# Spreading conv2's weights once, and running conv3 and y1 in quarters of the TensorE array, in a four-layer convolution chain

## What was changed

- conv2's weights: VectorE spreads them once, in fp32, into `w2bd` (three instructions in place of six); ScalarE rounds each block to `w2bd_h`, and VectorE subtracts to get `w2bd_l`. ScalarE's rounding of the packed weights and VectorE's subtraction on them go away.
- conv1: each half is made in two column pieces, which end in different PSUM banks; VectorE starts on the first piece when it is there.
- The residual `x` that is added by an identity matmul is done in two pieces, one before conv2 and one after conv2's first two row pieces. One dummy matmul (`keep_warm(WARM_CONV1, ...)`) goes away.
- conv3: each matmul takes 32 rows of the array in place of 64, so each (h, m) has rows of its own, and the column piece is the outer loop.
- y1: each (h, k) has 32 columns of the array of its own. The two k are no longer summed there; the gain, which contracts over the partitions, sums them. The low part of y1 goes to the other 64 partitions.
- `wd` times the gain moves from VectorE to ScalarE, and `wsum` is taken on two quarters of the partitions.
- y1's bias: the product with the mean is taken first, and one multiplication is left behind the power. `z_low(2)` moves ahead of the read of the average.
- `y1s` is no longer cleared.

```diff
--- before.py
+++ after.py
@@ -92,8 +92,6 @@
         bm4 = sb("bm4", [P, G])
         w1bd = sb("w1bd", [P, KT * 96])
         bm8s = sb("bm8s", [P, 8])
-        w2c_h = sb("w2c_h", [P, TAPS * OC], f32r)
-        w2c_l = sb("w2c_l", [P, TAPS * OC], f32r)
         w2bd_h = sb("w2bd_h", [P, 2, TAP, P], f32r)
         w2bd_l = sb("w2bd_l", [P, 2, TAP, P], f32r)
         w3bd = sb("w3bd", [P, C])
@@ -129,6 +127,7 @@
         y1s = sb("y1s", [P, 2, HALF], f32r)
         v0 = x_sb
         v = sb("v", [P, KT, N])
+        w2bd = v[:, 0, 0:2 * TAP * P].rearrange("p (b x o) -> p b x o", b=2, x=TAP)
         t2_h = sb("t2_h", [P, N], f32r)
         t2_l = sb("t2_l", [P, N], f32r)
         p2_h = sb("p2_h", [P, N], f32r)
@@ -201,7 +200,7 @@
             return ps[:, b:b + 2, :].rearrange("p b n -> p (b n)")
 
 
-        CONV1, CONV2, CONV3 = 0, 1, 2
+        CONV1, CONV2, CONV3 = (0, 7), 1, 2
         E_BANK, Y1_BANK, ZAVG_BANK = 6, 7, 6
         T2, P2, G2, GT = (0, 2), (1, 3), (4, 5), (2, 3)
         SCORE = (6, 0, 6, 0, 2, 0, 2, 0)
@@ -245,8 +244,8 @@
             sem(s) for s in ("pa_in", "pb_in", "w2t_in", "wz2_in", "w3t_in", "wz3_in"))
         mask_step, id_ready, bm_ready, bms_ready, const_ready = (
             sem(s) for s in ("mask_step", "id_ready", "bm_ready", "bms_ready", "const_ready"))
-        w1_zero, w1_ready, w2ch_ready, w2cl_ready, w2bdh_ready, w2bdl_ready, w3_ready = (
-            sem(s) for s in ("w1_zero", "w1_ready", "w2ch_ready", "w2cl_ready", "w2bdh_ready", "w2bdl_ready", "w3_ready"))
+        w1_zero, w1_ready, w2bd_ready, w2bdh_ready, w2bdl_ready, w3_ready = (
+            sem(s) for s in ("w1_zero", "w1_ready", "w2bd_ready", "w2bdh_ready", "w2bdl_ready", "w3_ready"))
         w2h_ready, w2l_ready, w3h_ready, w3l_ready = (sem(s) for s in ("w2h_ready", "w2l_ready", "w3h_ready", "w3l_ready"))
         zeros_ready, pad_zero, mcols_ready, mask_ready = sem("zeros_ready"), sem("pad_zero"), sem("mcols_ready"), sem("mask_ready")
         conv1_done, c1m_done, c1_done, c1h_ready, c1l_ready, c1h2_ready, c1l2_ready = (
@@ -316,7 +315,7 @@
             return ps[:, Z2 + n, 0:c.stop - c.start]
 
         GAIN_TILES = {2: 0, 3: 2, 4: 3}
-        N_CONST = 5 + ORDER + 1
+        N_CONST = 4 + ORDER + 1
 
         block = ctx.enter_context(nc.Block())
 
@@ -371,7 +370,6 @@
             nc.gpsimd.memset(yu_sum[:, 4:5], GN_EPS * C * N / P).then_inc(const_ready, 1)
             for o in range(ORDER + 1):
                 nc.gpsimd.memset(a2c[:, o:o + 1], ALPHA2[o]).then_inc(const_ready, 1)
-            nc.gpsimd.memset(as32(y1s[:, :, :]), 0.0).then_inc(const_ready, 1)
             pool.wait_ge(const_ready, N_CONST)
 
             pool.wait_ge(pb_in, 16)
@@ -466,13 +464,15 @@
             nc.scalar.activation(table_load[:, :], warm_w[:, 0:1], ACT.Exp)
 
             act.wait_ge(pa_in, 16)
-            nc.scalar.copy(w2c_h[:, :], w2c).then_inc(w2ch_ready, 1)
             nc.scalar.copy(m_cols[:, :].rearrange("p (c r) -> p c r", r=REP),
                            maskc.unsqueeze(2).broadcast_to([P, MC * MC, REP])).then_inc(mcols_ready, 1)
             act.wait_ge(mcols_ready, 1)
             nc.scalar.copy(m_full[:, :].rearrange("p (a r c) -> p a r c", a=MC, r=REP // 2),
                            m_cols[:, :].rearrange("p (a c) -> p a c", a=MC).unsqueeze(2).broadcast_to([P, MC, REP // 2, SIDE])
                            ).then_inc(mask_ready, 1)
+            for b, blocks in enumerate((2, 3)):
+                act.wait_ge(w2bd_ready, blocks)
+                nc.scalar.copy(w2bd_h[:, b], w2bd[:, b]).then_inc(w2bdh_ready, 1)
 
 
             def shifted(c, ready, count, done):
@@ -486,6 +486,8 @@
             shifted(c1_l, c1l_ready, 1, c1l2_ready)
             act.wait_ge(w3t_in, 16)
             nc.scalar.copy(w3_h[:, :, :], w3t_sb[:, :, :]).then_inc(w3h_ready, 1)
+            act.wait_ge(pb_in, 16)
+            nc.scalar.mul(ew[:, GAIN_COLS], wd, L1_GAIN).then_inc(wdg_ready, 1)
 
 
             def z_high(i):
@@ -514,7 +516,7 @@
             nc.scalar.activation(z_mv[:, 2:3], z_mv[:, 0:1], ACT.Square).then_inc(zq_done, 1)
             nc.scalar.activation(ew_lo[:, :], ew[:, :], ACT.Identity, scale=sel_l[:, 0:1]).then_inc(ewlo_ready, 1)
 
-            act.wait_ge(y1_done, 2)
+            act.wait_ge(y1_done, 2 * KT)
             act.wait_ge(y1b_done, 1)
             nc.scalar.activation(y1[:, :], bank(Y1_BANK), ACT.Identity, scale=z_rs[:, 0:1],
                                  bias=y1_b[:, 0:1]).then_inc(y1_ready, 1)
@@ -628,23 +630,24 @@
         def _(dve):
 
 
-            def expand(dst, src):
-                slots = as32(src).rearrange("p (s x o) -> p s x o", s=TAP, x=TAP)
+            def expand(src):
+                slots = src.rearrange("p (s x o) -> p s x o", s=TAP, x=TAP)
                 for b in range(2):
-                    yield nc.vector.tensor_tensor(
-                        dst[:, 0, :, rows(b)].rearrange("p x (g o) -> p x g o", g=G),
+                    nc.vector.tensor_tensor(
+                        w2bd[:, 0, :, rows(b)].rearrange("p x (g o) -> p x g o", g=G),
                         slots[:, b].unsqueeze(2).broadcast_to([P, TAP, G, OC]),
-                        bm4[:, :].unsqueeze(1).unsqueeze(3).broadcast_to([P, TAP, G, OC]), ALU.mult)
-                yield nc.vector.tensor_tensor(
-                    dst[:, 1].rearrange("p x (j o) -> p x j o", o=OC),
+                        bm4[:, :].unsqueeze(1).unsqueeze(3).broadcast_to([P, TAP, G, OC]), ALU.mult).then_inc(w2bd_ready, 1)
+                nc.vector.tensor_tensor(
+                    w2bd[:, 1].rearrange("p x (j o) -> p x j o", o=OC),
                     slots[:, 2].unsqueeze(2).broadcast_to([P, TAP, 2 * G, OC]),
-                    bm8s[:, :].unsqueeze(1).unsqueeze(3).broadcast_to([P, TAP, 2 * G, OC]), ALU.mult)
+                    bm8s[:, :].unsqueeze(1).unsqueeze(3).broadcast_to([P, TAP, 2 * G, OC]), ALU.mult).then_inc(w2bd_ready, 1)
 
             def low(dst, src, high):
                 return nc.vector.tensor_tensor(dst, src, as32(high), ALU.subtract)
 
             nc.vector.memset(w1bd[:, :], 0.0).then_inc(w1_zero, 1)
             nc.vector.memset(zeros, 0.0).then_inc(zeros_ready, 1)
+            nc.vector.memset(wsum[:, :], 0.0).then_inc(wsum_ready, 1)
             dve.wait_ge(zeros_ready, 1)
             for c in c1_h + c1_l:
                 nc.vector.tensor_copy(c, zeros.rearrange("p (r c) -> p r c", c=PADC)).then_inc(pad_zero, 1)
@@ -658,30 +661,25 @@
             dve.wait_ge(pa_in, 16)
             nc.vector.tensor_copy(w1v[0:MID, :, 0:OC], w1c[0:MID]).then_inc(w1_ready, 1)
             nc.vector.tensor_copy(w1v[MID:P, :, OC:2 * OC], w1c[MID:P]).then_inc(w1_ready, 1)
-            dve.wait_ge(w2ch_ready, 1)
             dve.wait_ge(bms_ready, 3)
-            high_blocks = expand(w2bd_h, w2c_h[:, :])
-            for _ in range(2):
-                next(high_blocks).then_inc(w2bdh_ready, 1)
-            low(w2c_l[:, :], w2c, w2c_h[:, :]).then_inc(w2cl_ready, 1)
-            dve.wait_ge(w2cl_ready, 1)
-            low_blocks = expand(w2bd_l, w2c_l[:, :])
-            for _ in range(2):
-                next(low_blocks).then_inc(w2bdl_ready, 1)
+            expand(w2c)
+            dve.wait_ge(w2bd_ready, 3)
+            dve.wait_ge(w2bdh_ready, 1)
+            low(w2bd_l[:, 0], w2bd[:, 0], w2bd_h[:, 0]).then_inc(w2bdl_ready, 1)
 
             m_rows = m_full[:, :].rearrange("p (r c) -> p r c", c=SIDE)
             dve.wait_ge(mask_ready, 1)
-            dve.wait_ge(conv1_done, 2)
             dve.wait_ge(pad_zero, 4)
             inner = slice(1, SIDE + 1)
             for n, r in enumerate(CONV2_ROWS):
-                nc.vector.tensor_tensor(c1m[:, r], bank(CONV1).rearrange("p (r c) -> p r c", c=SIDE)[:, r], m_rows[:, r],
+                dve.wait_ge(conv1_done, 2 * (n + 1))
+                nc.vector.tensor_tensor(c1m[:, r], bank(CONV1[n]).rearrange("p (r c) -> p r c", c=SIDE)[:, r], m_rows[:, r],
                                         ALU.mult).then_inc(c1m_done, 1)
                 dve.wait_ge(c1m_done, n + 1)
                 nc.vector.scalar_tensor_tensor(out=c1_h[0][:, r, inner], in0=c1m[:, r], scalar=0.0, in1=m_rows[:, r],
                                                op0=ALU.max, op1=ALU.mult).then_inc(c1h_ready, 1)
-            next(high_blocks).then_inc(w2bdh_ready, 1)
-            next(low_blocks).then_inc(w2bdl_ready, 1)
+            dve.wait_ge(w2bdh_ready, 2)
+            low(w2bd_l[:, 1], w2bd[:, 1], w2bd_h[:, 1]).then_inc(w2bdl_ready, 1)
             nc.vector.scalar_tensor_tensor(out=c1, in0=c1m, scalar=0.0, in1=m_rows, op0=ALU.max, op1=ALU.mult).then_inc(c1_done, 1)
             dve.wait_ge(c1h_ready, 2)
             dve.wait_ge(c1_done, 1)
@@ -692,8 +690,10 @@
                                     bm4[:, :].unsqueeze(2).broadcast_to([P, G, MID]),
                                     ALU.mult).then_inc(w3_ready, 1)
             dve.wait_ge(pb_in, 16)
```

(64 more changed lines are left out.)

## The computation

```python
# layer 0: grouped convolutions (G = 4), the mask is 8 x 8 per group, expanded
out = x * m1
out = relu(gconv(out, w1, 0))            # conv1: 256 -> 64 channels, 1x1
out = out * m2
out = relu(gconv(out, w2, 1))            # conv2: 64 -> 64 channels, 3x3, 16 inputs per group
out = out * m2
out = gconv(out, w3, 0)                  # conv3: 64 -> 256 channels, 1x1
z = relu(out + x)

# layer 1
mu, var = mean(z), var(z)                # over all channels and pixels
y = einsum('bchw,mc->bmhw', (z - mu) * rsqrt(var + 1e-6), W_down)   # y1: 256 -> 8 channels
v = z + 0.3 * einsum('bmhw,mc->bchw', y, W_down)

# layer 2 projects v by Wt, Wp and Wg (128 x 256 each), then softmax attention, Wz, batch norm
# layer 3 projects its input by its own Wt, Wp and Wg, then Taylor attention, Wz, group norm
```

## Where the time went without the edit

| what | value |
|---|---|
| median of 3 runs | 90.78 us (90.71 to 90.98) |
| profiled execution | 90.49 us, its span 88.7 us |
| granted TensorE clock | 1.000 over the span |
| busy: PE | 82.8 us, 93% of the span |
| busy: PEld | 63.0 us, 71% |
| busy: DVE | 65.6 us, 74% |
| busy: ACT | 49.4 us, 56% |
| busy: POOL | 34.6 us, 39% |
| chain that ended last | PE 78%, DVE 7%, DMA 5%, ACT 4%, issue 2% |

### One profiled run, no edit

The page is one execution under the profiler, slowest core; times in us unless marked ns, Lnnn a source line. Parts: engine busy times, 40 slices in busy tenths (PEclk is TensorE's granted clock), DMA queues, the critical chain, the costliest instruction groups (busy, mean ns, idle before and its releaser), DMA issues.

```text
span 88.7 us, 1355 instructions
## 1 busy us (share of the span) xinstructions
PE 82.8 (93%) x454; PEld 63.0 (71%) x454; DVE 65.6 (74%) x152; ACT 49.4 (56%) x95; POOL 34.6 (39%) x51
## 2 busy tenths in 40 slices
PE   6989999999999999999999999999998999998920
PEld 2322857687487788889898999998965978565710
DVE  5977993894695974999386758886599997687730
ACT  4253250895266399996894949810026554571850
POOL 6902346598207005902969542900032015020400
PEclk9999999999999999999999999999999999999999
DMA  2899000000000000000000000000000000000075
GB/s 51 304 398 381 18 0 0 0 0 0 0 4 7 0 0 0 0 0 0 7 4 0 0 0 0 0 0 7 0 0 0 0 0 0 0 4 0 0 257 216
DMA packets 2278, 3.68 MB, mean 41 GB/s; under 512 B 224, under 2 KB 1632, under 8 KB 2272
## 3 DMA queue, kind: packets, MB, share of 16 engines
q1 hardware_dynamic: 1984, 3.18, 9.8%
q10 hardware_dynamic: 288, 0.42, 1.5%
HBM read 2.55 MB, written 1.05 MB: 41 GB/s over the span
## 4 chain that ended last, share of the span: by engine, by line
PE 78%; DVE 7%; DMA 5%; ACT 4%; issue 2%; DVEq 0%; ACTq 0%
PE ps L1125 13%; PE ps L1206 10%; PE ps L1092 9%; PE ps L1107 8%; PE ps L950 6%; DMA pa<-in_pack_a 5%; PE ps L1084 4%; PE ps L993 3%; PE ps L994 3%; PE ps L999 3%; PE ps L983 2%; PE ps L939 2%; PE ps L1041 2%; DVE bn_st L809 2%; PE ps L972 2%
## 5 line engine op out<-in xcount | busy, mean ns | idle before, releaser
L760 DVE TENSOR_REDUCE nmx<-ps 128x1 f32<-128x1024 f32 x8 | 9.8, 1222 | 5.3 <-PE ps L1092 5.2
L543 ACT CAST et_h<-ps 128x512 fp32r<-128x512 f32 x16 | 8.6, 589 | 3.5 <-PE ps L1107 2.9
L644 DVE TENSOR_TENSOR et_l<-ps,et_h 128x512 fp32r<-128x512 f32 x16 | 10.2, 681 | 0.4 <-ACT et_h L543 0.4
L537 ACT ACTIVATE ex<-ps,nmx 128x1024 f32<-128x1024 f32 x8 | 9.1, 1132 | 0.0
L1107 PE MATMUL ps<-ident,ex 128*128 128x128 f32 x64 | 8.4, 274 | 0.0
L931 PE MATMUL ps<-const-bfloat16-1.0 128*128 128x512 bf16 x22 | 7.4, 479 | 0.8 <-PEq L1315 0.8
L1107 PEld LDWEIGHTS ps<-ident,ex 128*128 128x128 f32 x64 | 7.3, 140 | 1.0 <-issue 0.2
L428 POOL TENSOR_TENSOR v<-x_sb,z 128x512 f32<-128x512 f32 x4 | 5.2, 1302 | 5.1 <-ACT x_sb L549 5.0
L1084 PE MATMUL ps<-p_h,t_h 128*128 128x512 f32 x16 | 6.6, 414 | 0.0
L1092 PE MATMUL ps<-p_h,t_l 128*128 128x512 f32 x16 | 6.4, 400 | 0.0
L1092 PE MATMUL ps<-p_l,t_h 128*128 128x512 f32 x16 | 6.3, 395 | 0.0
(11 more groups left out here) (216 smaller groups left out, 203.2 us busy)
## 6 DMA issues: line engine op xcount, KB each, us to landing
x_sb<-in_x SPq DMA_DIRECT2D x2, 512.0 KB, 4.5
out<-z SPq DMA_DIRECT2D x4, 128.0 KB, 2.0
w2t_sb<-in_w2t SPq DMA_DIRECT2D x1, 384.0 KB, 5.5
w3t_sb<-in_w3t SPq DMA_DIRECT2D x1, 384.0 KB, 5.8
wz_in_sb<-in_wz3t SPq DMA_DIRECT2D x1, 256.0 KB, 6.0
out<-z SPq DMA_DIRECT2D x1, 256.0 KB, 2.6
out<-z ACTq DMA_DIRECT2D x1, 256.0 KB, 2.8
pb<-in_pack_b SPq DMA_DIRECT2D x1, 164.0 KB, 4.9
```

Of the source, the lines that this page charges most:

```text
L537: nc.scalar.activation(ex[:, i % 2, :], pair(SCORE[i]), ACT.Exp, bias=nmx[:, i:i + 1], accum_out=rsum[:, i:i + 1]).then_inc(ex_done, 1)
L543: nc.scalar.copy(et_h[:, b * HT:(b + 1) * HT, ms(i)], bank(TRANS + b).rearrange("p (j n) -> p j n", j=HT)).then_inc(eth_ready, 1)
L644: return nc.vector.tensor_tensor(dst, src, as32(high), ALU.subtract)
L760: nc.vector.tensor_reduce(nmx[:, i:i + 1], pair(SCORE[i]), axis=AX.X, op=ALU.max, negate=True).then_inc(mx_done, 1)
```

## Measured

The edit saved 1.2% of the run time.

The change takes the kernel from 90.76 us (90.71 to 90.98, 4 runs) to 89.67 us (89.40 to 90.01, 4 runs): ratio 0.9882, 95% interval 0.9847 to 0.9917. That is 1.09 us, about half of the 2.15 us forecast.

What follows compares the result with a forecast made beforehand. Up to the gain, TensorE waiting on small steps of other engines was taken as the bound; 0.7 (conv2) + 0.95 (conv3) + 0.9 (y1) - 0.4 (wait before the average) = 2.15 us gave 88.6 us, range 88.0 to 89.5.

Steps and rivals of the forecast that it cites:

- That quarters of the array run side by side: conv3 and y1: four matmuls run at once, taking about 1.0 and 0.95 us; if only two at a time, about 90.0 us.
- conv3's term, net of the wait behind it: conv3 falls from 1.96 to about 1.0 us, 0.95 less; TensorE then waits some 0.4 us before the average.
- conv2's term: conv2: VectorE reaches conv1's first piece 0.35 us earlier, no stalls left, half the residual inside costs 0.4 us; 0.7 us gained.
- The engine named for that wait: Before the average: statistics wait for GpSimd's two relus, 2.96 us that nothing shortens, starting only about 0.8 us earlier.
- The bias with one step less behind the power: y1's bias: one 0.21 us step and its gap less, 0.25 us, on a parallel branch; only keeps TensorE from waiting.
- That nothing is lost behind the gain: After the gain TensorE is nearly always busy, so what the gain wins, 2.15 us, arrives at the end.
- The rival of a fallen clock: conv2 at half clock, from the missing dummy matmul and new gaps: near 91.5 us; given little, 0.03 for any slower result.

## Looking back

### Why the prediction was wrong

The forecast was 88.6 us, 2.15 us faster; measured were 89.67 us, 1.09 us faster. The main cause of the measured gain is y1, the projection of z to 8 channels: with each of its four products in 32 columns of the array of its own, it took 0.99 us in place of 1.87, and from there to the first scores of the attention the chain of waits stays on TensorE. With only the parts of layer 1 changed (y1, its bias and smaller moves) the span was 0.8 us shorter and the kernel 0.66 us faster (0.44 to 0.86 by the interval of the ratio). What was missed is how little of the other two terms arrived: by the chains of waits 0.15 us of the 0.55 forecast for conv3, and 0.32 us of the 0.7 for conv2.

**That quarters of the array run side by side** was right. conv3, the third convolution, fell from 1.96 to 1.16 us (1.0 was forecast), y1 from 1.87 to 0.99 us (0.95 was forecast). The Trainium skill, "TensorE: Matmul & The Clock Gate", section "Measured speedup vs the span model", has a measured speedup of 3.07 for four row tiles and of 2.38 for three column tiles. Against two side by side the traces here show 1.7 times for conv3 and 1.9 times for y1, so they agree that tiles run side by side, also for fp32.

**conv3's term, net of the wait behind it, failed.** TensorE and a second path meet at the average, small matmuls that take the mean and variance of z over the partitions. The second path is the statistics of z, which VectorE and ScalarE take from conv3's output. The forecast was 0.95 us gained by conv3 and 0.4 us given back in front of the average, 0.55 net. With only conv3 changed, the kernel took 90.72 us against 90.78, a ratio of 0.9997 (0.9978 to 1.0015): nothing that can be measured, and 0.14 us in the trace. Two steps were wrong. First, conv3 was to bring this second path forward a little (its relus 0.8 us earlier, of which conv2's term makes 0.7). But ScalarE started on the first output block 1.14 us after conv3's start both before and after, and the square that ends this path came 7.05 us after conv2's end in both kernels, with only conv3 changed too. Second, the path was taken to have 0.4 us of slack. The square ended at 20.96 and the average started at 21.31, which is 0.35 us on the timeline. Only 0.14 us of it arrived: when TensorE waits, the average starts 0.14 us behind the end of the square, and its first pair of matmuls takes 0.35 us in place of 0.28. TensorE's idle time in front of the average was 0.30 us with conv3 alone and 0.24 us in the changed kernel, where there was none before. With half of the statistics left out, the same change of conv3 was worth 0.66 us (90.17 to 89.51 us), and 0.70 us in the trace: it was the statistics that took it.

**The engine named for that wait was the wrong one.** The forecast put it on GpSimd's two relus, 2.96 us. After the change the chain goes through VectorE's residual sum, ScalarE's six passes over the blocks from 15.55 to 18.95 us, and two of the four `bn_stats`, the first of which waited 0.27 us for ScalarE; GpSimd's relus, 16.33 to 19.29, were through 0.35 us before the last statistics began at 19.64. This is read from the trace; no run made one of these engines faster.

**conv2's term was mis-sized.** 0.7 us was forecast for the second convolution, half of it from an earlier start and half from stalls inside it. Counted from the landing of the weights, VectorE reached the first piece of conv1 (the first mask) 0.16 us earlier (2.45 us in place of 2.61) and not 0.35: it now waits 0.18 us for ScalarE's rounding of the spread weights before it. The first twelve matmuls of conv2 also ended 0.16 us earlier (5.22 us in place of 5.38). The second twelve need 2.76 us (12 at 0.23) and took 3.53 us before and 2.94 after, so the stalls fell from 0.77 to 0.18 us, 0.59 us less, but the half of the residual put between them took 0.43, which leaves 0.16. Together that is the 0.32 us measured. With only the parts of conv1 and conv2 changed, conv2 ended 0.30 us earlier after the landing and the span was 0.2 us shorter, but the kernel took 90.92 us against 90.78 and was not faster. With the residual wholly ahead of conv2 as well it took 90.68 us, and conv2 was 0.24 us shorter; the intervals of the two times overlap.

**The bias with one step less behind the power** was rightly given no term of its own. ScalarE's copy of y1 now waits for the bias and starts at 23.17, but the first low part of y1 was ready near 25.3 us and TensorE reached the gain, the product that brings y1 into the projections, at 25.99, so TensorE did not wait for it. It was not tried alone.

**That nothing is lost behind the gain** was right as far as the end of layer 2's attention. The first scores came 1.09 us earlier, and the end of the attention, at 62.00 us in place of 63.10, 1.10 us earlier.

**The rival of a fallen clock** did not happen: the granted clock was 1.000 over the profiled span, without the dummy matmul too. Its price was also put too low. Without its stalls conv2 takes about 4.4 us (1.63 + 3.53 - 0.77), so at half the clock it would cost about 4.4 us more and end near 93.0 us by this estimate, not 91.5.

**Outside of the span** about 0.2 us went that the forecast had not counted. The spans say 1.3 us, the times 1.09 us. With conv3 alone this part was 1.80 us as before (10 runs); with the parts of conv1 and conv2 alone it was 2.14 us (10 runs, from 2.08 to 2.93), with layer 1 alone 2.05 us. Why it grows with some of the programs is open: no run isolates it.

By the chains of waits the sum closes: 0.32 us to conv2's end, 0.15 us from there to y1 and 0.80 us from y1 to the scores make 1.27, and the three parts changed one at a time gave 0.30, 0.14 and 0.85 us. By their times they do not add up: 0.06 us for conv3, 0.66 for layer 1 and 0.14 us lost for conv1 and conv2 make 0.58 of the 1.09 us. Part of what is missing lies outside of the span, where the kernels with layer 1 and with conv1 and conv2 changed took 0.24 and 0.33 us more than the kernel before, and the whole change about 0.2. By their median spans (0, 0.8 and 0.2) they make 1.0 of the 1.3 us; where the other 0.3 us lies is open.

### What to carry to other kernels

Ahead of a join of two paths a shorter stage is worth at most the slack between them: read from the timeline when the other path is ready at the join (here 20.96 us, against TensorE's 21.31), and which output starts that path. Take off what the hand-over itself costs once TensorE waits: of the 0.35 us here 0.14 us arrived. A faster stage that delivers its first block no earlier gives the other path nothing. Work that stands behind the join, where the chain of waits is TensorE alone, is worth nearly its full time (for y1 0.80 and 0.85 us by two chains, of 0.88), so it is the part to shorten first; the Trainium skill says in "Perfetto Trace Analysis", section "Optimization Strategies", to "optimize those engines that are blocking the critical path", and here these were VectorE and ScalarE once conv3 was short.

### What the runs showed of the hardware that was not expected

- The time outside of the span is not the same for all versions of one kernel: 1.81 us as the median of 25 runs of the kernel before, 1.80 with conv3 changed, and 2.05 to 2.14 in the three others that were set against it, which is as much as the gain of a whole part of the change.
- The landing of the first load moved from 5.00 us (the kernel before) to 5.36 us (the changed kernel with half of the statistics left out) between profiles of kernels that issue it alike, at 0.80 us.
